# A GRU with a mixture-of-experts FFN on one core: two DMA transposes per tile replaced by TensorE transposes and ScalarE copies

**Trace summary.** How to read it: one execution, slowest core, us unless ns; L and a number is a source line. 1 busy time by engine, 2 the same in 40 slices (tenths; PEclk the granted TensorE clock), 3 DMA queues, 4 the chain that set the end, 5 groups by cost and what they waited for, 6 DMA issues and landing times.

```text
span 1484.0 us, 86600 instructions
## 1 busy us (share of the span) xinstructions
PE 1365.1 (92%) x36810; PEld 1173.7 (79%) x36810; DVE 1040.9 (70%) x4116; ACT 784.3 (53%) x2177; POOL 411.6 (28%) x850
## 2 busy tenths in 40 slices
PE   2888887899999999999999999999999999997885
PEld 1887787888888888888888889888888888864442
DVE  7788887777777777777777777777777777763332
ACT  6677675555555555555554555555555555543332
POOL 1011112123323232223233332323222323344433
PEclk9899988799999999999999999999999999999998
DMA  8444412224334433443343333334333344346773
GB/s 293 120 138 141 127 55 74 64 45 68 68 64 64 66 68 65 67 65 65 66 71 64 65 66 70 63 68 71 65 57 71 66 66 64 65 80 120 130 105 51
DMA packets 230778, 121.08 MB, mean 82 GB/s; under 512 B 173183, under 2 KB 205951, under 8 KB 230400
## 3 DMA queue, kind: packets, MB, share of 16 engines
q1 hardware_dynamic: 212448, 81.91, 27.2%
q0 software_dynamic: 17952, 33.64, 12.3%
HBM read 59.12 MB, written 35.72 MB: 64 GB/s over the span
## 4 chain that ended last, share of the span: by engine, by line
PE 77%; DVE 10%; DMA 6%; issue 4%; SPq 1%; ACT 1%; POOL 1%; DVEq 0%; POOLq 0%; ACTq 0%
PE gn_bank L1361 12%; PE gz_ps L1361 12%; PE b_ps L1383 8%; PE gi_ps L1383 8%; PE y_ps L1427 8%; PE a_ps L1414 7%; PE gr_ps L1352 6%; PE gr_ps L1346 6%; PE b_ps L1414 6%; DVE wexp L1032 2%; DMA xgt<-wih 2%; DMA out_y<-wih,mt 1%; PE tr_ps L1447 1%; DMA wih<-h_tok,mt 1%; DMA mt<-meta 1%
## 5 line engine op out<-in xcount | busy, mean ns | idle before, releaser
L1361 PE MATMUL gz_ps<-hlog,whh 128*128 128x32 f16 x8192 | 247.2, 177 | 4.0 <-issue 3.8
L1361 PE MATMUL gn_bank<-hlog,whh 128*128 128x32 f16 x8192 | 246.4, 177 | 4.1 <-issue 3.9
L645 POOL DMA_INDIRECT out_y<-work,mt x57 | 93.8, 1646 | 490.8 <-PE gz_ps L1361 350.9
L1361 PEld LDWEIGHTS gz_ps<-hlog,whh 128*128 128x128 f16 x8192 | 225.3, 96 | 5.2 <-issue 4.9
L1361 PEld LDWEIGHTS gn_bank<-hlog,whh 128*128 128x128 f16 x8192 | 224.7, 96 | 5.0 <-issue 4.9
L1346 PEld LDWEIGHTS gr_ps<-hlog,whh 128*128 128x128 f16 x4096 | 131.0, 96 | 60.2 <-DVE hlog L1075 32.1
L830 ACT ACTIVATE rs<-rpre,sc 128x64 f32<-128x64 f32 x256 | 88.6, 346 | 164.6 <-DVE rpre L1049 164.2
L1346 PE MATMUL gr_ps<-hlog,whh 128*128 128x16 f16 x4096 | 141.7, 170 | 32.0 <-DVE hlog L1075 27.3
L1427 PE MATMUL y_ps<-wexp,work 128*128 x639 | 159.5, 382 | 10.2 <-DMA work<-hid 7.9
L1383 PE MATMUL b_ps<-xs,wih 128*128 128x64 f16 x4752 | 160.4, 197 | 4.4 <-issue 3.2
L1383 PEld LDWEIGHTS b_ps<-xs,wih 128*128 128x128 f16 x4752 | 151.6, 100 | 6.0 <-issue 4.3
(11 more groups left out here) (207 smaller groups left out, 2280.1 us busy)
## 6 DMA issues: line engine op xcount, KB each, us to landing
wexp<-in_w_units SPq DMA_DIRECT2D x46, 256.0 KB, 4.0
x_raw<-in_x_feat SPq DMA_DIRECT2D x32, 256.0 KB, 4.2
out_y<-in_x_tok SPq DMA_DIRECT2D x16, 512.0 KB
h_tok<-xrow SPq DMA_DIRECT2D x32, 256.0 KB, 2.1
wexp<-in_w_hh SPq DMA_DIRECT2D x4, 768.0 KB, 6.6
wexp<-in_w_inproj SPq DMA_DIRECT2D x4, 768.0 KB, 11.9
wexp<-in_w_units SPq DMA_DIRECT2D x15, 192.0 KB, 4.6
mt<-meta SPq DMA_DIRECT2D x71, 1.0 KB, 2.5
```

Of the source, the lines that this page charges most:

```text
L645: pool.indirect_dma_start(out=out, out_offset=bass.IndirectOffsetOnAxis(ap=mt[:, j % RING, 0:1].bitcast(I32), axis=0), in_=ysc[y_slot(j)], ...
L1361: mm = pe.matmul(dst[:, j], whh[:, i, k, m * P:(m + 1) * P], h[:, k], start=False, stop=True, skip_group_check=True)
```

**Old kernel.**

- median of 3 runs: 1486.53 us (1481.36 to 1486.6)
- profiled execution, own time: 1486.6 us
- its span: 1484.0 us
- TensorE busy (matmul / weight load): 92% / 79%
- VectorE / ScalarE / GpSimd busy: 70% / 53% / 28%
- granted TensorE clock, mean: 0.967

**Task.**

```python
def cell(h, x):
    gi = x @ W_ih + b_ih
    gh = h @ W_hh + b_hh
    i_r, i_z, i_n = jnp.split(gi, 3, axis=-1)
    h_r, h_z, h_n = jnp.split(gh, 3, axis=-1)
    r = jax.nn.sigmoid(i_r + h_r)
    z = jax.nn.sigmoid(i_z + h_z)
    n = jnp.tanh(i_n + r * h_n)
    h_new = (1.0 - z) * n + z * h
    return (h_new, h_new)
...
scores = jnp.einsum('btd,ed->bte', x, Wg)
topk_s, topk_i = jax.lax.top_k(scores, TOP_K)
probs = jax.nn.softmax(topk_s, axis=-1)
...
for e in range(E):
    h = jax.nn.silu(jnp.einsum('btd,hd->bth', x, W1[e])) * jnp.einsum('btd,hd->bth', x, W2[e])
    y = y + w[..., e:e + 1] * jnp.einsum('bth,dh->btd', h, W3[e])
...
x = x + _L0_ffn_ref(_L0_cond_ref(cond_2048, x, ...), L0_ffn_Wg, ...)
```

**Modification.** Both DMA transposes go from SyncE's queue. Block X (8 transposes on TensorE into the bank `tr_ps`, then a ScalarE copy of 128x1024 fp16 values to `xT`) turns the gathered rows of a tile in the time step before its A. Block T (6 transposes, then a copy of 128x768) turns the hidden values and stands behind the next tile's A; in the tail behind the next tile's B. In the tail X uses the bank `gn_bank`, which the recurrence has left. The block that turns the routed states (R1) shares `tr_ps` with them.

```diff
-            before = [], [("D0", j - 1)], [("D1", j - 1)], []
+            before = [("T", j - 1)], [("D0", j - 1)], [("D1", j - 1)], []
             work += ([("A", j)], [("B", j)], [], [])[s] + (before[s] if j else [])
...
+        if (t + 1 - FIRST) % CYCLE == 0 and t + 1 >= FIRST:
+            work += [("X", (t + 1 - FIRST) // CYCLE)]
...
         if j + 1 < TILES:
-            tail += [("E", j + 1)]
+            tail += [("E", j + 1), ("X", j + 1)]
...
         if j < TILES:
             tail += [("B", j)]
+        if j - 1 < TILES:
+            tail += [("T", j - 1)]
...
-            def turn_gathered(j):
-
-                sp.wait_ge(x_gathered[j % 4], 16 * (j // 4 + 1))
-                if j:
-                    sp.wait_ge(b_mm, j if j <= MAIN_TILES else j - 1)
-                sp.dma_start_transpose(xT[x_slot(j)], xg[g_slot(j)]).then_inc(gathered_turned[j % 2], 16)
-
-            def turn_hidden(j):
-
-                sp.wait_ge(ffn_ops, ffn(j, "HID_LO"))
-                if j:
-                    sp.wait_ge(d_mm, j)
-                sp.dma_start_transpose(hidT, hid16[:].rearrange("p i n -> p (i n)")).then_inc(hid_turned, 16)
...
-            take_up(MAIN_TILES + 2)
-            for j in range(MAIN_TILES + 1, TILES):
-                turn_gathered(j)
-                if j - 2 >= MAIN_TILES:
-                    turn_hidden(j - 2)
-                if j + 2 < TILES:
-                    if stage(j + 2) == LAST and stage(j + 1) < LAST:
-                        store_rows(LAST)
-                    take_up(j + 2)
-            turn_hidden(TILES - 2)
-            turn_hidden(TILES - 1)
+
+            for j in range(MAIN_TILES + 2, TILES):
+                if stage(j) == LAST and stage(j - 1) < LAST:
+                    store_rows(LAST)
+                take_up(j)
...
+            def take_turned(j):
+                act.wait_ge(tr_mm, TR_NO["T", j] + 1)
+                if j:
+                    act.wait_ge(d_mm, j)
+                S.copy(hidT[:].rearrange("p c t -> p (c t)"), tr_ps[:, 0:2 * HB * P]).then_inc(tr_taken, 1)
+
+            def take_x(j):
+                if j:
+                    act.wait_ge(b_mm, j if j <= MAIN_TILES else j - 1)
+                dst = xT[x_slot(j)].rearrange("p c t -> p (c t)")
+                if j <= MAIN_TILES:
+                    act.wait_ge(tr_mm, TR_NO["X", j] + 1)
+                    S.copy(dst, tr_ps[:]).then_inc(tr_taken, 1)
+                else:
+                    act.wait_ge(x_mm, j - MAIN_TILES)
+                    S.copy(dst, gn_bank[:].bitcast(F16)).then_inc(x_taken, 1)
...
                     if s == 0:
                         gate_sigmoid(j)
+                        if j:
+                            take_turned(j - 1)
...
+                if t >= FIRST - 1 and s == CYCLE - 1:
+                    take_x(j + 1)
...
             for j in range(MAIN_TILES, TILES):
                 gate_sigmoid(j)
+                if j + 1 < TILES:
+                    take_x(j + 1)
                 if j > MAIN_TILES:
                     take_y(j - 2)
                 else:
                     probabilities(LAST)
+                take_turned(j - 1)
                 magnitude(j)
                 hidden_hi(j)
             take_y(TILES - 2)
+            take_turned(TILES - 1)
             take_y(TILES - 1)
...
+            def turn_x(j):
+                pe.wait_ge(x_gathered[j % 4], 16 * (j // 4 + 1))
+                dst = tr_ps[:]
+                if j > MAIN_TILES:
+                    dst = gn_bank[:].bitcast(F16)
+                    if j - 1 > MAIN_TILES:
+                        pe.wait_ge(x_taken, j - 1 - MAIN_TILES)
+                elif TR_NO["X", j]:
+                    pe.wait_ge(tr_taken, TR_NO["X", j])
+                for c in range(2 * K):
+                    mm = pe.transpose(dst[:, c * P:(c + 1) * P], xg[g_slot(j)][:, c * P:(c + 1) * P], ident[:])
+                mm.then_inc(tr_mm if j <= MAIN_TILES else x_mm, 1)
+
+            def turn_hidden(j):
+                pe.wait_ge(ffn_ops, ffn(j, "HID_LO"))
+                if TR_NO["T", j]:
+                    pe.wait_ge(tr_taken, TR_NO["T", j])
+                for i in range(2):
+                    for b in range(HB):
+                        at = (i * HB + b) * P
+                        mm = pe.transpose(tr_ps[:, at:at + P], hid16[:, i, b * P:(b + 1) * P], ident[:])
+                mm.then_inc(tr_mm, 1)
```

More of the change, by code:

```diff
@@ L152, in gru_moe_kernel @@
             tail += [("B", j)]
-    TR_NO = {b: n for n, b in enumerate([b for b in main + tail if b[0] == "R1"])}
+        if j - 1 < TILES:
+            tail += [("T", j - 1)]
+    TR_NO = {b: n for n, b in enumerate([b for b in main + tail if b[0] in ("T", "R1")
+                                              or b[0] == "X" and b[1] <= MAIN_TILES])}
     ROUTED_BEFORE_A, BATCH_BEFORE_B, B_BEFORE_BATCH = {}, {}, {}
@@ L420, in gru_moe_kernel @@
         x_gathered = [sem(f"x_gathered_{i}") for i in range(4)]
-        gathered_turned = [sem(f"gathered_turned_{i}") for i in range(2)]
+        x_mm = sem("x_mm")
+        x_taken = sem("x_taken")
         a_mm = sem("a_mm")
@@ L427, in gru_moe_kernel @@
         hid_hi = sem("hid_hi")
-        hid_turned = sem("hid_turned")
         ffn_ops = sem("ffn_ops")
@@ L594, in _ @@
                             take_up(j + 1)
-                    elif t == base(j) - 2:
-                        turn_gathered(j)
-                    elif t == base(j) + 3:
-                        turn_hidden(j)
-            take_up(MAIN_TILES + 2)
-            for j in range(MAIN_TILES + 1, TILES):
-                turn_gathered(j)
-                if j - 2 >= MAIN_TILES:
-                    turn_hidden(j - 2)
-                if j + 2 < TILES:
-                    if stage(j + 2) == LAST and stage(j + 1) < LAST:
-                        store_rows(LAST)
-                    take_up(j + 2)
-            turn_hidden(TILES - 2)
-            turn_hidden(TILES - 1)
+            for j in range(MAIN_TILES + 2, TILES):
+                if stage(j) == LAST and stage(j - 1) < LAST:
+                    store_rows(LAST)
+                take_up(j)
         @block.gpsimd
@@ L626, in gather @@
                 if j - 3 > MAIN_TILES:
-                    pool.wait_ge(gathered_turned[(j - 3) % 2], 16 * ((j - 3) // 2 + 1))
+                    pool.wait_ge(x_mm, j - 3 - MAIN_TILES)
                 elif j > MAIN_TILES:
@@ L630, in gather @@
                 elif j:
-                    pool.wait_ge(gathered_turned[(j - 1) % 2], 16 * ((j - 1) // 2 + 1))
+                    pool.wait_ge(tr_mm, TR_NO["X", j - 1] + 1)
                 else:
@@ L857, in hidden_hi @@
                 if j:
-                    act.wait_ge(hid_turned, 16 * j)
+                    act.wait_ge(tr_mm, TR_NO["T", j - 1] + 1)
                 S.activation(hid16[:, 0, 0:HE], hid[:], ACT.Copy, scale=hscale[:, 0:1]).then_inc(hid_hi, 1)
+            def take_turned(j):
[13 more added lines that the diff above has]
+                    S.copy(dst, gn_bank[:].bitcast(F16)).then_inc(x_taken, 1)
             def take_rows(g):
@@ L1398, in up @@
                 if w == 0:
-                    pe.wait_ge(gathered_turned[j % 2], 16 * (j // 2 + 1))
+                    if j <= MAIN_TILES:
+                        pe.wait_ge(tr_taken, TR_NO["X", j] + 1)
+                    else:
+                        pe.wait_ge(x_taken, j - MAIN_TILES)
                     if j:
@@ L1421, in down @@
                 if todo[0] == DOWN[0]:
-                    pe.wait_ge(hid_turned, 16 * (j + 1))
+                    pe.wait_ge(tr_taken, TR_NO["T", j] + 1)
                     if j:
@@ L1498, in run @@
                     up(n, 1)
+                elif kind == "T":
+                    turn_hidden(n)
+                elif kind == "X":
+                    turn_x(n)
                 elif kind == "D0":
```

**Effect.** The kernel now needs 1.2% more time.

| | before | after |
|---|---|---|
| median | 1483.97 us (4 runs) | 1501.69 us (4 runs, 1500.92 to 1502.82) |
| ratio | | 1.0116 (95% interval 1.0095 to 1.0138) |
| span of the profiled execution | 1484.0 us | 1501.1 us |
| start of the last time step | 1318.18 us | 1352.10 us |
| from there to the end (called the tail here) | 165.8 us | 149.0 us |

The kernel after is 1.2% slower. It loses 33.9 us before the last time step and wins 16.8 us behind it; 33.9 - 16.8 = 17.1 us is the difference of the spans.

A forecast was written before the change was run, and what follows sets the result against it. The prediction took TensorE to bound the time steps, busy for all 200 us from 600 to 800. From 1486.5 us, plus 39 for transposes, plus 2 for copies, minus 16 in the tail, gave 1511; it predicted 1510, range 1499 to 1522.

The forecast's parts named there:

- The price in the time steps: Up to the recurrence's end: 52 groups of eight transposes at 0.44 us and 50 of six at 0.33 add 39 us.
- 2 us for the ScalarE copies: In the time steps: the gathered rows' copy stands ahead of the late z seed, for which 2 us are added.
- The tail: About 20 tiles without recurrence: TensorE waits for DMA transposes and gathers wait behind them; the change takes 16 us off.
- an idle time of 34 us: TensorE, 1340 to 1484 us: transposes fill about 14 us, some 12 stay idle at the end, 8 are won.
- a higher clock: In the tail: a fuller TensorE should be granted a higher clock, worth about 5 us of 110.
- the tail's first 20 us: From 1320 to 1340 us: a gain of 3 us.
- the serial adds to the output: In the tail: 4.84 us a tile, under the 6.3 us that TensorE needs, so they do not limit.
- The strongest way to the other side: Tail wins 35 us or more, time steps absorb half the transposes: about 1472 us; faster by over 0.5% given 0.05.

**Why the prediction was right, and where it missed.**

**The main cause.** The kernel became 17.7 us slower (1483.97 to 1501.69), because TensorE has no idle time in the time steps, and the DMA transposes that it took over had cost it almost nothing there. The new transposes stand in TensorE's queue at full price: 0.44 us for the eight of a tile's gathered rows and 0.34 us for the six of its hidden values. So the last time step began 33.9 us later, and the tail behind it, where TensorE had waited, won back only 16.8 us. With the TensorE transposes inside the time steps alone, and DMA transposes in the tail, the kernel took 1517.42 us, a ratio of 1.0198; with TensorE transposes in the tail alone it took 1474.53 us, a ratio of 0.9909. The change is the product of a loss and a smaller gain (0.9909 x 1.0198 = 1.0105, against 1.0116 measured).

**The price in the time steps: right in size for the one group, too high for the other.** The prediction took 55 ns per transpose from the timeline and 39 us for 52 groups of eight and 50 of six. The steps that got the eight grew by 0.44 us in the mean (4.56 to 5.01 and 4.60 to 5.03), 52 x 0.44 = 23 us, as forecast. The steps that got the six (those with A, the first product of a tile) grew by 0.34 us in the median, but by 0.24 us in the mean, so these gave 50 x 0.24 = 12 us and not 16.5. This is the term that was mis-sized: before the change such a step was on average 0.12 us longer than its median, and after it only 0.01 to 0.05 us. It holds in all eight traces: the mean of these steps was 4.44 to 4.46 us in the three with DMA transposes in the time steps, and 4.68 to 4.71 us in the five with TensorE's. Why is open. The DMA transposes may have delayed TensorE a little; one gap of the kernel before began 0.23 us after SyncE had issued a DMA transpose (at 861.94 us):

```profile
862.58 0.38 PE L1361 MATMUL gn_bank<-hlog,whh 128*128 128x32 f16 x9 [0.41 <-issue]
```

Or the new transposes may have filled delays that stood in these steps anyway; no run has neither kind. TensorE's recorded gaps of over 0.1 us, from 300 us to the last step, nearly all with no releaser shown, don't decide it: they sum to 7.4 to 8.6 us in the three traces and to 2.5 to 7.8 us in the five.

**2 us for the ScalarE copies: nothing seen.** The prediction feared that the copy of the gathered rows, ahead of the z seed (the ScalarE operation that puts the input's part of gate z into its bank for TensorE), would hold the step. The copies took 1.01 and 0.79 us, as estimated. With both copies of the main tiles cut to 8 columns, the step lengths stayed the same to 0.01 us in the median, and the last time step began no earlier. ScalarE is busy for 116 of 200 us in this stretch even with them.

**The tail: the size was right, 16 us forecast and 16.8 us measured, but the mechanism was told too simply.** The prediction had TensorE waiting in the tail for the DMA transposes, the gathers held behind them in SyncE's queue, and an idle time of 34 us of which transposes would fill 14, 8 be won and 12 stay; 5 us more from a higher clock, and 3 from the tail's first 20 us, made 16. Over the whole tail, TensorE's idle time fell from 38.1 to 14.9 us. Its new transposes add 19 x 0.44 + 21 x 0.34 = 15.5 us there, but its busy time grew by 6.3 us only (127.8 to 134.1), while its mean granted clock rose from 0.91 to 0.98; so about 8 us come from idle time and 9 from the clock, the latter by difference. The end state is as forecast: TensorE is full in the tail's middle at a clock of 1.00 and takes 6.30 us per tile. The closeness of the total is partly luck, as the clock gave more than forecast and the tail's length differs by 2.7 us between two traces of the same code (149.0 and 151.7 us), by how TensorE's clock was granted at its start.

Two things were not in it. First, the serial adds to the output: the prediction said that at 4.84 us a tile they do not limit. After the change that is so, but before it the chain of waits ran from add to add from 1449.94 us to the end at 1484.0, and 8.7 of the 16.8 us were won behind the last A product (27.5 to 18.8 us). Second, the gain does not come simply from the fact that nobody waits for a DMA transpose any more. With the whole change, and idle DMA transposes issued in the tail for which nobody waits, in the old order, the tail took 169.2 us, against 149.0 with the change and 165.8 before. With the old order and waits in SyncE's queue but without these transfers it took 157.6 us. Moving the loads ahead of the DMA transposes in the kernel before gave nothing (ratio 1.0024, 0.9995 to 1.0054). So of the 20 us that the idle transposes and their order cost, about 8.6 us are the loads of tile entries held back by waits, and 11.6 us the transposes' own time: the DMA engines were 0.82 busy where it was 0.33, and gathers landed in 4.6 us instead of 3.4 in the median. The split is rough, as single traces on two chips are compared, and the whole times of the change and of the run with the old order overlap in their intervals (ratios 1.0095 to 1.0138 and 1.0104 to 1.0205). Whether it is the transposes' place in SyncE's queue or their load on the DMA engines was not separated.

The two stages are not wholly apart either: with the TensorE transposes in the tail alone, the tail took 155.6 us. The first load of tile entries left 7.5 us behind the last step's start instead of 3.4, and TensorE's first A product there ran at half clock.

**The net.** Forecast 1510 us from a kernel before of 1486.5, so about +24 us; measured +17.7 us (1501.69). Most of the difference is the 5 us of the hidden-value group and the 2 us of the copies. The strongest way to the other side was a tail with 35 us less, and time steps that absorb half of the transposes. The tail gave 16.8 us and kept 14.9 us of idle time, and the steps, with a full TensorE, absorbed 5 of 39 us.

**What the DMA transposes cost the DMA engines.** The page's queue rows, before and after:

```profile
q1 hardware_dynamic: 212448, 81.91, 27.2%
```

```profile
q1 hardware_dynamic: 80672, 49.32, 11.5%
```

The rows give packets, MB and the share of the 16 DMA engines' time. By difference, the transposes were 32.6 MB in 131,776 packets of 247 bytes. Their packets took 0.272 x 1484.0 - 0.115 x 1501.1 = 231 us of the 16 engines, 7.1 us per MB; the transfers that stayed take 173 us for 49.32 MB, 3.5 us per MB, in packets of 611 bytes. The Trainium skill, page "Advanced Engine Details and Errata", section "X-Bar Transpose (TRN2)", says that "TRN2 transpose DMAs are as fast as regular DMAs". Per byte this case's trace does not agree: they took twice the time of the others in the same queue, and the measurement decides. Per packet they were no slower, 28 ns of one engine against 34 ns, so the small packets may be the whole reason; no run here separates the two.

The Trainium skill, page "VectorE: DVE Perf Modes", section "The three transpose paths", gives a 128x128 transpose of bf16 values 390 ns on TensorE and 1309 ns by DMA. The same page, section "Rules for kernel authors", advises TensorE where PSUM will do as the destination. The trace agrees on which is faster (219 ns for one TensorE transpose of fp16 values; 4.2 us in the median until the transfer of eight by DMA had landed), and also shows that the faster path lost: what counts in the time steps is the 55 ns each that a full TensorE pays, against a DMA latency that TensorE hardly waited for there.

**What to carry to other kernels.**

Before moving work from a slow engine to a fast one, ask stage by stage which of the two has idle time. Here the same move cost 34 us where TensorE was full and the DMA latency was hidden, and won 17 us where TensorE was waiting. Making it in the second stage alone gave a kernel 0.9% faster than before (1474.53 us). Look also at what ends last in a stage: half of the gain lay behind the last tile's first product, where a chain of adds had ended last. And a transfer for which nobody waits is still not free: here, together with the waits in front of it, it cost 20 us of the tail.

**What the runs showed of the hardware that was not expected.**

- DMA transposes of 2-byte values from SBUF to SBUF took twice the DMA time per byte of the other transfers in the same queue (7.1 against 3.5 us of the 16 engines per MB), in packets of 247 bytes against 611; per packet they were no slower (28 against 34 ns of one engine).
- Beside idle DMA transposes, 39 in 169 us, the serial adds to DRAM went from about 5.2 us each (in the kernel before, towards its end) to 6.9 us, past TensorE's 6.30 us per tile.
- TensorE's granted clock fell to 0.50 at the tail's start in all three traces where it had been without work for about 2 us in the last time step (1.96 to 1.98 us). Where transposes of tile 51 stood in that step and the gap was about 1.5 us, it stayed at 1.00 in four traces of five.
- In the time steps, six transposes that take 0.34 us of TensorE's queue lengthened the steps with A by 0.24 us in the mean, although TensorE showed no wait for a DMA there. Its mechanism stays open.
